# Key loads of the prelude issued by GpSimd instead of SyncE

## The diff under test

The loads of key chunks (`load_key`) and of the tiles of the first eight key jobs (`load_kjob`) leave SyncE's program and enter GpSimd's, among the differences of the jobs. The first starts when the fourth value chunk has landed. The loads of the first eight jobs count on new semaphores `s_kin_first`; the later eight jobs are still loaded by SyncE.

```diff
+        s_kin_first = [sem(f"s_kin_first{i}") for i in range(3)]
@@ SyncE
-            load_key(0)
-            load_key(1)
-            load_kjob(kjob_tile(0), 0)
-            load_kjob(kjob_tile(1), 1)
-            load_key(2)
             transpose_h(0)
-            load_key(3)
-            sp.wait_ge(s_rows_ps, 3)
-            sp.wait_ge(s_asq, DT)
-            load_kjob(kjob_tile(2), 2)
-            load_key(4)
-            load_key(5)
             load_x(1)
             store_v(0)
             store_q(0)
             for j in range(8):
-                if j == 1:
-                    load_key(6)
                 transpose_kjob(j)
-                if j and j + 2 < 8:
-                    next_kjob(j + 2)
-                if j == 0:
-                    store_v(1)
-                if j == 2:
-                    load_key(7)
-                    store_v(2)
+                if j < 3:
+                    store_v(j + 1)
                 if j == 4:
-                    store_v(3)
@@ GpSimd
             def kjob(buf, n):
                 s = kj_f[buf]
-                gp.wait_ge(s_kin[buf], 32 * (n + 1))
+                if n < 3:
+                    gp.wait_ge(s_kin_first[buf], 32 * (n + 1))
+                else:
+                    gp.wait_ge(s_kin[buf], 32 * (n - 2))
...
+            def load_key(s):
+                if s >= 2:
+                    gp.wait_ge(s_ksq_a, 2 * (s - 1))
+                    gp.wait_ge(s_ksq_d, 2 * (s - 1))
+                gp.dma_start(key_in[s % 2], key_c[s]).then_inc(s_key[s % 2], 16)
+
+            def load_kjob(j):
+                if j >= 3:
+                    gp.wait_ge(s_kT[j % 3], 16 * (j // 3))
+                for c in range(2):
+                    gp.dma_start(kj_in[j % 3][c], key_t[8 * (j // 4) + j % 4 + 4 * c]).then_inc(s_kin_first[j % 3], 16)
+
+            gp.wait_ge(s_val[3], 16)
+            load_key(0)
+            load_key(1)
+            load_kjob(0)
+            load_kjob(1)
+            load_key(2)
+            load_key(3)
+            gp.wait_ge(s_rows_ps, 3)
+            gp.wait_ge(s_asq, DT)
+            load_kjob(2)
+            load_key(4)
+            load_key(5)
             for j in range(8):
                 kjob(j % 3, j // 3)
+                if j in (1, 2):
+                    load_key(5 + j)
+                if j and j + 2 < 8:
+                    load_kjob(j + 2)
```

More of the change, by code:

```diff
@@ L324, in _ @@
             sp.dma_start(x_in, x_p[0]).then_inc(s_x, 16)
[L326 to L330, removed]
             def load_kjob(tile, buf):
@@ L349, in transpose_kjob @@
                 sp.dma_start_transpose(k7_blocks[j // 4][:, j % 4], kj_rows[buf]).then_inc(s_kT[buf], 16)
-            def next_kjob(j):
-                sp.wait_ge(s_kT[j % 3], 16 * (j // 3))
-                load_kjob(kjob_tile(j), j % 3)
             def store_v(n):
```

## The computation

```python
h = relu(layernorm(x))
q = h @ Wq.T + bq;  k = key @ Wk.T + bk;  v = value @ Wv.T + bv
scores = (q @ k.T) / sqrt(4096) * adj
scores = where(abs(scores) < 1e-5, -1e9, scores)
out = x + (softmax(scores) @ v) @ Wm.T + bm
```

## Baseline

| what | value |
|---|---|
| median of the runs | 1548.57 us |
| profiled execution, its own time | 1548.58 us |
| its span in the trace | 1546.8 us |
| TensorE matmul busy | 1494.4 us (97%) |
| VectorE / ScalarE / GpSimd busy | 1146.6 / 685.5 / 117.8 us |
| TensorE busy from 55 to 240 us | 150.82 of 185 us |
| DMA queue q1 (all issued by SyncE) | 281.07 MB |

### One profiled run, no edit

How to read it: one execution, slowest core, us unless ns; L and a number is a source line. 1 busy time by engine, 2 the same in 40 slices (tenths; PEclk the granted TensorE clock), 3 DMA queues, 4 the chain that set the end, 5 groups by cost and what they waited for, 6 DMA issues and landing times.

```text
span 1546.8 us, 19281 instructions
## 1 busy us (share of the span) xinstructions
PE 1494.4 (97%) x7194; PEld 720.4 (47%) x7194; DVE 1146.6 (74%) x1949; ACT 685.5 (44%) x869; POOL 117.8 (8%) x103
## 2 busy tenths in 40 slices
PE   7886999999999999999999999999999999999998
PEld 3443444555544555555445444444444444444443
DVE  5666688787879778787887557777777777777774
ACT  3355545555555545554544333333333333333332
POOL 0102200000000000100001000111101101011110
PEclk9888999999999999999999999999999999999999
DMA  9459818677775778577585999677666666766654
GB/s 355 125 165 260 207 52 214 175 163 177 182 194 142 198 183 203 151 185 194 148 188 144 283 262 261 174 174 174 174 173 174 174 174 174 174 173 174 174 123 109
DMA packets 425424, 282.31 MB, mean 183 GB/s; under 512 B 363633, under 2 KB 363633, under 8 KB 425074
## 3 DMA queue, kind: packets, MB, share of 16 engines
q1 hardware_dynamic: 425330, 281.07, 69.9%
HBM read 147.86 MB, written 42.99 MB: 123 GB/s over the span
## 4 chain that ended last, share of the span: by engine, by line
PE 87%; DVE 5%; DMA 3%; SPq 2%; issue 2%; ACT 1%; DVEq 0%; ACTq 0%
PE bank L733 41%; PE bank L675 36%; PE bank L645 5%; PE bank L638 2%; PE bank L572 1%; DMA arena<-in_L_gnn_key_dram 1%; PE bank L585 1%; SPq L349 1%; DMA arena<-k_scr 1%; DMA arena<-arena 1%; DVE arena L1072 1%; SPq L427 1%; DVE arena L1057 1%; DVE arena L1051 0%; PE bank L625 0%
## 5 line engine op out<-in xcount | busy, mean ns | idle before, releaser
L733 PE MATMUL bank<-arena 128*128 128x512 f16 x3072 | 705.2, 380 | 3.1 <-DMA arena<-arena 3.1
L675 PE MATMUL bank<-arena 128*128 128x512 f16 x2688 | 625.4, 380 | 4.2 <-DMA arena<-k_scr 3.5
L733 PEld LDWEIGHTS bank<-arena 128*128 128x128 f16 x3072 | 301.0, 98 | 367.5 <-DMA arena<-arena 3.6
L675 PEld LDWEIGHTS bank<-arena 128*128 128x128 f16 x2688 | 262.9, 98 | 318.3 <-DVE arena L1265 5.6
L911 ACT ACTIVATE arena<-arena 128x1024 f32<-128x1024 f32 x128 | 134.9, 1054 | 408.8 <-DVE arena L1280 408.8
L919 ACT ACTIVATE arena<-arena,neg_max 128x2048 f32<-128x2048 f32 x64 | 128.0, 1999 | 133.2 <-DVE neg_max L1299 133.2
L1280 DVE SCALAR_TENSOR_TENSOR arena<-arena,c_all 128x1024 f32<-128x1024 f32 x128 | 168.0, 1313 | 19.3 <-DVE arena L1257 3.2
L1292 DVE CUSTOM_DVE_ANT_0 arena<-arena 128x1024 f32<-128x1024 f32 x128 | 157.4, 1230 | 19.1 <-DVE arena L1289 1.0
L1307 DVE SCALAR_TENSOR_TENSOR arena<-arena 128x1024 f16<-128x1024 f32 x128 | 155.6, 1216 | 4.0 <-ACT arena L933 4.0
L1253 DVE SCALAR_TENSOR_TENSOR arena<-bank,inv_qk,arena 128x512 f32<-128x512 f32 x64 | 48.0, 750 | 138.6 <-PE bank L675 138.6
L933 ACT ACTIVATE arena<-arena 128x1024 f16<-128x1024 f32 x128 | 134.1, 1048 | 4.7 <-DMA arena<-arena 3.7
(11 more groups left out here) (163 smaller groups left out, 893.1 us busy)
## 6 DMA issues: line engine op xcount, KB each, us to landing
arena<-in_adj_dram SPq DMA_DIRECT2D x64, 1024.0 KB, 6.2
q_scr<-arena SPq DMA_DIRECT2D x16, 896.0 KB, 5.9
arena<-q_scr SPq DMA_DIRECT2D x16, 896.0 KB, 5.5
arena<-in_L_gnn_value_dram SPq DMA_DIRECT2D x8, 1024.0 KB, 14.3
arena<-in_x_dram SPq DMA_DIRECT2D x16, 512.0 KB, 4.9
arena<-in_L_gnn_key_dram SPq DMA_DIRECT2D x8, 1024.0 KB, 8.1
arena<-in_L_gnn_key_dram SPq DMA_DIRECT2D x32, 256.0 KB, 3.3
o_scr<-arena SPq DMA_DIRECT2D x32, 256.0 KB, 3.1
```

The costliest lines, as they stand in the source:

```text
L675: ins = nc.tensor.matmul(bank[target][:, :], q7[b % 2][:, hq, qo, f * P:(f + 1) * P], k7[u][:, :, ko, hk, f, :], start=(first and i == 0), ...
L733: last = nc.tensor.matmul(bank[O_BANK + r][:, :], pT[j % 2][:, hp, q % 2 * 4 + k, :], v16[:, t, hv, :], start=(t == 0 and i == 0), stop=(t ...
```

## A guess before measuring

The prediction took TensorE to bound the main loop, carrying earlier gains through unchanged: 3 us (first key maximum) + 3 (job loop) - 2 (values' delay), about 4 us less. It expected 1544.5 us, within 1533 to 1557.

## Measured

New time over old: 1.016, so slower.

The kernel became slower: 1572.83 us (1570.47 to 1575.57) against 1549.26 us before, in runs side by side; ratio 1.016, interval 1.0137 to 1.0183. That is 23.6 us more, outside the predicted range.

The account below looks back on a forecast made before the run.

Parts of the forecast that it names:

- the 3 us counted as a gain in the job loop: Product loop: tiles go once the transpose before has landed, jobs 3 to 7 come 2 to 5 us earlier; 3 us gained.
- the full engines (share 1.08): Before the main loop: DMA engines are full, share 1.08, so an earlier issue is not a landing earlier by as much.
- strongest counter-case: Job loads: slow issue and two queues slowing each other, six later jobs each 2 us later; about 1562 us; slower over 0.5%: 0.25.
- the order on GpSimd ties each job to a transpose: Job loop: differences of job 2 stand behind job 3's loads and transpose 0's landing; ScalarE gets job 2 some 5 us later.
- The gain of 3 us at the first key maximum: TensorE's 8.4 us wait for the first key maximum: about 3 us back, chunk 3 no longer behind the transpose of h.
- The delay of the values: Before the product loop: first keys start beside the last value loads and may delay the values' scale by 2 us.
- The issue time on GpSimd: Loads moved to GpSimd: it takes 2 to 3 us per load to issue, part of the case for about 1562 us.

## Review

### Why the prediction was wrong

The prediction was about 4 us less, 1544.5 us, within 1533 to 1557; measured were 1572.83 us, 23.6 us more than before.

**The cause is two moves, and they add up.** The first puts key chunks 6 and 7 (1 MB loads) into GpSimd's queue beside the transposing DMAs of the key jobs in SyncE's queue, and these slow down. The second moves a store of value rows in SyncE's list ahead of the transpose of job 3, which has to wait for it. With the chunks put back into SyncE's queue and the stores put back at their old places, the rest of the change still on GpSimd, the kernel took 1549.82 us against 1548.41 us before (ratio 1.0005, 0.9992 to 1.0019). With only the chunks put back it took 1559.69 us, with only the stores put back 1563.42 us. From these the chunks cost some 13 us and the stores some 9 us of the 23.6. Moved singly in the kernel before, the chunks cost 7.1 us and the stores 7.7 us. So the chunks cost about 6 us more when the early loads and the tiles of the jobs are on GpSimd too; as they also stood at other places of GpSimd's program there, the reason for these 6 us is not shown.

**The step that failed first: the 3 us counted as a gain in the job loop.** They rest on each job's tiles going when an earlier transpose has landed, with that landing as quick as before. With the two chunks in GpSimd's queue beside them, the transposes of jobs 1 and 2 took 27 and 21.5 us to land, where none of the jobs' took more than 11.6 us before. So the differences of job 3 began 20.2 us late, where jobs 3 to 7 had been expected 2 to 5 us earlier. The DMA engines were nearly as busy and did less: from 116 to 165 us they moved 174 GB/s instead of 277. With chunks 6 and 7 alone moved, 669 packets of SyncE's queue passed in 5 us; without GpSimd's packets 6494 passed in 10 us. The prediction read the full engines (share 1.08) as a limit on what could be gained, and its sum had no term for a second queue taking rate away from the first. It did name transposes and loads slowing each other as its strongest counter-case, at 1562 us with 2 us for each job; that part of the mechanism came true, and the size was too small.

**The step that was missing: the stores.** The diff also moves the fourth store of values from behind the transpose of job 4 to ahead of that of job 3, and the third from behind that of job 2 to behind that of job 1. The sum had no term for it. The fourth store needs product step 15, which on VectorE stands behind the first split of job 4, so SyncE held a transpose that was ready at 157.35 us until 167.06 us. Moved alone, with every load left in SyncE's queue, the stores cost 7.7 us (1556.0 against 1548.29 us).

**What was right: the order on GpSimd ties each job to a transpose.** The prediction had ScalarE get job 2 some 5 us later, as its differences come to stand behind the landing of the transpose of job 0; ScalarE waited 6.4 us for them. The differences of job 3 did stand behind the tiles of job 4 and with them behind the landing of the transpose of job 1. But this costs little while the transposes are quick: the tiles alone moved, in that same order, took 1549.71 us against 1548.75. Nor does another order help while they are slow: with the differences ahead of the loads the kernel took 1570.75 us, as the tiles of job 3 then took 20.95 us to land.

**The gain of 3 us at the first key maximum** was 1.1 us in that wait (8.4 to 7.3 us). Key chunk 3 no longer stood behind the transpose of h, but left later than before, at 76.53 us instead of 73.40: chunk 2 ahead of it in GpSimd's program waited until 75.31 us for the squares of chunk 0, which stand in the product loop, and this loop had started later. At the end no gain shows: with only the early loads moved this wait was 6.9 us, and the kernel was no faster (1550.29 against 1548.75 us).

**The delay of the values was put at 2 us.** Their last maximum was taken 6.8 us later (48.66 instead of 41.84 us) and the product loop started 7.9 us later (66.11 instead of 58.22 us), so this term was too small by a factor of three to four at that place. At the end it does not show: with only the early loads moved, the loop started 6.3 us late and the kernel took 1550.29 us against 1548.75, a ratio of 1.0008 (0.9992 to 1.0024). In the changed kernel, with the early loads held back until the last value chunk had landed, it took 1568.28 us against 1572.83, with overlapping intervals; whether the delay costs something there is open.

**The issue time on GpSimd**, feared at 2 to 3 us per load, was 0.77 us for a chunk and about 0.55 us for a tile.

The Trainium skill says, on its page "DMA: Bandwidth & Descriptors", section "Issuing engines are not separate DMA queues", that DMAs of SyncE, ScalarE and GpSimd end on the same 16 DMA engines and interleave there, and that issuing from several engines saves only the time of the issue. The trace agrees: in the 5 us named above both queues' packets take time on the same engines, 92.3% and 32.6%. Here the issue time that could be saved was 0.38 us for chunk 7 and 1.05 us for the tiles of a job.

What stays open: why a transpose loses so much more than the bytes of its neighbour would take, and whether it is the mixing of two queues or GpSimd's queue that does it. Loads issued by ScalarE were not tried. A second queue alone is not enough: with only the tiles of the jobs (two loads of 256 KB for each job) left in GpSimd's queue in that stretch, both chunks and the stores at their old places, the DMA engines moved 270 GB/s from 118 to 130 us and no transpose took over 13.1 us to land.

### What to carry to other kernels

A load that left SyncE's queue here did not leave the DMA engines. Where transposing DMAs set the pace, look at what will be in flight beside them; in this kernel two 1 MB loads cost 7 to 14 us less in the transposes' own queue. When lines of an in-order list are moved to another engine, go through what stays in the list as well: each wait that comes to stand ahead of another DMA is a new dependency, and here stores that were not in the name of the change cost, moved alone, as much as the two chunks (7.7 and 7.1 us). Where several small parts are changed at once, undo them in pairs: singly they explained 17.3 of the 23.6 us (chunks 7.1, tiles 1.0, early loads 1.5, stores 7.7), and only undoing both causes together, which took the kernel back to 1549.82 us against 1548.41, showed that nothing larger than some 3 us was left behind.

### What the runs showed of the hardware that was not expected

- Transposes in SyncE's queue and 1 MB loads in GpSimd's slowed each other far beyond their bytes. From 128 to 138 us of the changed kernel both queues together moved 137 GB/s on engines that were busy most of the time; with transposes and a store but no GpSimd packets it was 240 GB/s from 168 to 178 us. With the loads in the transposes' own queue it had been 231 GB/s from 126 to 136 us in the kernel before.
- By an estimate from these windows (share times 16 engines times 10 us, over the packets), a packet of SyncE's queue held an engine for 53 ns on average beside GpSimd's loads, and for 32 ns with the loads in its own queue. So a high busy share did not mean a high rate.
- The loads suffer too: a chunk that was in flight then took 19.7 us to land, against a median of 8.1 us in SyncE's queue before.
- Issuing from GpSimd is cheap here, 0.77 us for 1 MB, but a load is put behind whatever GpSimd waits for: 19.38 us in one place.
